# Gathering edge tiles instead of items in a four-layer graph network, with the first layer's second picks moved to ScalarE

**Profiler page.** One profiled execution on the slowest core, in us unless ns is written; L12 is line 12 of the kernel. 1 busy time (PEld: TensorE's weight loads), 2 busy tenths in 40 slices (PEclk: granted clock), 3 DMA queues, 4 the chain that ended last, 5 costly groups with the idle time before them and its releaser, 6 DMA issues. The chain is left out here.

```text
span 1869.5 us, 37035 instructions
## 1 busy us (share of the span) xinstructions
PE 1432.5 (77%) x8212; PEld 957.0 (51%) x8212; DVE 1389.8 (74%) x3708; ACT 756.6 (40%) x2366; POOL 1039.9 (56%) x1187
## 2 busy tenths in 40 slices
PE   1755528757777777787774688999999999999887
PEld 1644527533334333343343456677776777767642
DVE  4878877756555555555574876799999999999967
ACT  0422208541111111111143672465565655655555
POOL 3255500037777777777723707677777777777400
PEclk9555555677776788767767799999999999999995
DMA  4677710147777777777734436466767666667522
GB/s 103 191 173 191 190 45 8 43 147 228 220 230 219 223 223 219 227 220 220 216 109 88 111 94 167 127 195 191 196 191 197 193 192 192 193 189 199 146 76 87
DMA packets 329791, 311.61 MB, mean 167 GB/s; under 512 B 173044, under 2 KB 267150, under 8 KB 328741
## 3 DMA queue, kind: packets, MB, share of 16 engines
q1 hardware_dynamic: 268485, 168.81, 32.0%
q0 software_dynamic: 45328, 123.85, 23.9%
q10 hardware_dynamic: 15808, 17.04, 2.8%
HBM read 230.71 MB, written 78.75 MB: 166 GB/s over the span
## 5 line engine op out<-in xcount | busy, mean ns | idle before, releaser
L1929 POOL DMA_INDIRECT arena<-l_table,src_idx x440 | 465.1, 1057 | 218.0 <-issue 100.6
L1200 POOL DMA_INDIRECT arena<-gcn_table,src_idx x440 | 418.9, 952 | 295.7 <-POOLq L1065 157.4
L1305 PE MATMUL banks<-arena,onehot 128*128 128x272 f32 x880 | 374.1, 555 | 149.9 <-DVE onehot L1316 53.0
L1351 DVE TENSOR_TENSOR acc<-acc,banks 128x272 f32 x440 | 192.7, 438 | 224.2 <-PE banks L1305 218.9
L1305 PEld LDWEIGHTS banks<-arena,onehot 128*128 128x128 f32 x880 | 195.2, 254 | 299.8 <-issue 108.0
L2101 ACT ACTIVATE x<-banks 128x512 f32<-128x512 f32 (+1 forms) x233 | 138.1, 593 | 274.9 <-PE banks L2008 132.5
L1259 ACT ACTIVATE place_ring<-banks,ones 128x512 bf16<-128x512 f32 x110 | 75.6, 687 | 426.7 <-PE banks L1291 425.5
L2002 PE MATMUL banks<-xr_parts,place_ring 128*128 x1320 | 219.9, 276 | 15.6 <-DMA place_ring<-places_d 8.0
L2147 ACT ACTIVATE x<-arena,wbuf 128x64 f32<-128x64 f32 x880 | 222.3, 341 | 2.3 <-PE banks L2071 1.5
L2302 DVE TENSOR_TENSOR acc<-acc,banks 128x264 f32 x440 | 185.1, 421 | 26.5 <-DVE acc L2302 14.4
L2008 PE MATMUL banks<-arena,ident 128*128 128x260 f32 x660 | 200.1, 385 | 0.0
(11 more groups left out here) (394 smaller groups left out, 2352.2 us busy)
## 6 DMA issues: line engine op xcount, KB each, us to landing
onehots_d<-onehot SPq DMA_DIRECT2D x110, 256.0 KB, 2.6
onehot<-onehots_d SPq DMA_DIRECT2D x56, 256.0 KB
acc<-src_rows_d SPq DMA_DIRECT2D x110, 128.0 KB, 3.7
acc<-dst_rows_d SPq DMA_DIRECT2D x110, 128.0 KB, 4.2
places_d<-place_ring SPq DMA_DIRECT2D x110, 128.0 KB, 3.4
place_ring<-places_d SPq DMA_DIRECT2D x110, 128.0 KB
place_ring<-attr_parts_d SPq DMA_DIRECT2D x440, 32.0 KB
x<-onehots_d SPq DMA_DIRECT2D x54, 256.0 KB
```

The source lines that it names most:

```text
L1200: pool.indirect_dma_start(g_ring[:, t % RING, 0:FEAT], None, gcn_table, bass.IndirectOffsetOnAxis(ap=src_idx[:, t:t + 1], axis=0)).then_in ...
L1305: pe.matmul(bank[u % ACC_BANKS][:, 0:GCN_COLS], onehot[:, u, :], g_ring[:, u, :], start=True, stop=True).then_inc(summed1, 1)
L1351: dve.tensor_tensor(into, into, bank[t % ACC_BANKS][:, 0:GCN_COLS], ALU.add).then_inc(added1, 1)
L1929: pool.indirect_dma_start(slots[:, t % SLOTS, :], None, l3_table, bass.IndirectOffsetOnAxis(ap=src_idx[:, t:t + 1], axis=0)).then_inc(rows ...
```

**Starting point.**

| what | value |
|---|---|
| time, median of 3 runs | 1870.54 us (1870.22 to 1871.34) |
| profiled execution, its span | 1871.41 us, 1869.5 us |
| GpSimd busy over the span | 1039.9 us (56%) |
| TensorE busy over the span | 1432.5 us (77%) |
| VectorE busy over the span | 1389.8 us (74%) |
| first layer's pick loop | from 95 to 247 us |
| second layer's edge stage | from 393 to 956 us |
| granted clock of TensorE there, 500 to 700 us | 0.74 of full speed |

**Reference program.**

```python
h = jnp.maximum(_layernorm(x, axis=-1), 0.0)
x = x + L0(h, ...)   # e = leaky_relu(el[src] + er[dst]); softmax over each dst; sum of alpha * z[src]; gate
h = jnp.maximum(_layernorm(x, axis=-1), 0.0)
x = x + L1(h, ...)   # GCN: out = segment_sum(norm * (batch_norm(h) @ W)[src], dst); relu(out + bias)
...
x = x + L3(h, edge_index, edge_attr, ...)  # GATv2; its loops need segment_sum(edge_attr, dst)
```

**Patch.** Three parts. In the first layer, the second pick of a chunk (the destination's value, 12 columns) goes to a PSUM bank of its own, and ScalarE instead of VectorE copies it out. In the second layer, gathers and attribute loads run over the 416 edge tiles, into a ring of 32 rows; TensorE reads the ring slot of an item's edge tile from a table into registers, 20 at a time. The copy of the attributes into item order is gone. For the gathers by edge tile, the source table is loaded and turned (edges onto partitions) in the block of the segment maximum.

```diff
@@ first layer, picks
+                def keep_second(t, slot):
+                    act.wait_ge(vals_ready, t + 1)
+                    act.copy(er_picked[:, bass.ds(t * CHUNK, CHUNK), :].rearrange("p u k -> p (u k)"),
+                             bank[2 + slot][:, 0:CHUNK * 3]).then_inc(second_kept, 1)
...
+                def mask_and_keep(t, slot, rnd):
+                    keep_second(t - MASKS, slot % 2)
+                    mask(t, slot)
+                tile_loop(act, EDGE_CHUNKS - MASKS, MASKS, mask_and_keep, first=MASKS)
...
                         pe.wait_ge(picks_done, t - 1)
+                        hold(pe, "pe", second_kept, t - 1)
...
-                        ins = pe.matmul(bank[slot][:, CHUNK * VALS + u * 3:CHUNK * VALS + u * 3 + 3], place_ring[:, slot, 1, e],
+                        ins = pe.matmul(bank[2 + slot][:, u * 3:u * 3 + 3], place_ring[:, slot, 1, e],
...
-                    dve.tensor_copy(er_picked[:, bass.ds(t * CHUNK, CHUNK), :].rearrange("p u k -> p (u k)"),
-                                    bank[slot][:, CHUNK * VALS:CHUNK * VALS + CHUNK * 3]).then_inc(picks_done, 1)
@@ block of the first normalisation
-                def attrs(b):
-                    if b >= 2:
-                        pool.wait_ge(attrs_out[b - 2], 16)
-                    pool.indirect_dma_start(attr_stage[b % 2], None, io["edge_attr"],
-                                            bass.IndirectOffsetOnAxis(ap=group_i[:, b:b + 1], axis=0)).then_inc(attrs_in[b], 16)
-                attrs(0)
-                attrs(1)
...
@@ block of the segment maximum
+                sp.dma_start(src_rows_i, io["src_tiles"].rearrange("(b p) e -> p b e", b=BLOCKS)).then_inc(src_rows_in, 16)
...
+                pe.wait_ge(src_rows_made, 1)
+                for b in range(BLOCKS):
+                    ins = pe.transpose(bank[6][:, b * EDGE_BLOCK:(b + 1) * EDGE_BLOCK], src_rows_f[:, b, :], ident[0:EDGE_BLOCK, 0:EDGE_BLOCK])
+                ins.then_inc(src_turned, 1)
...
+                dve.tensor_copy(src_rows_f, src_rows_i).then_inc(src_rows_made, 1)
...
+                c.mark(dve.tensor_copy(edge_src, bank[6][:, 0:EDGE_TILES]))
@@ second layer, edge stage
-                for t in range(ITEMS):
-                    if t >= RING:
-                        pool.wait_ge(summed1, t - RING + 1)
-                    pool.indirect_dma_start(g_ring[:, t % RING, 0:FEAT], None, gcn_table,
-                                            bass.IndirectOffsetOnAxis(ap=src_idx[:, t:t + 1], axis=0)).then_inc(rows1_in[t % RING], 16)
+                for e in range(EDGE_TILES):
+                    if e >= RING:
+                        pool.wait_ge(summed1, e - RING + 1)
+                    pool.indirect_dma_start(edge_ring[:, e % ROWS_KEPT, 0:FEAT], None, gcn_table,
+                                            bass.IndirectOffsetOnAxis(ap=edge_src[:, e:e + 1], axis=0)).then_inc(rows1_in[e % RING], 16)
...
+                    if c < EDGE_TILES // CHUNK:
+                        at = c * CHUNK % ROWS_KEPT
+                        sp.dma_start(edge_ring[:, at:at + CHUNK, FEAT:GCN_COLS],
+                                     io["edge_attr"][c * CHUNK:(c + 1) * CHUNK, :].rearrange("u (e f) -> e u f", e=P)
+                                     ).then_inc(attrs_landed[slot], 16)
...
+                pe.wait_ge(slots_known, 1)
                 for t in range(ITEMS):
                     u = t % RING
+                    if t % G == 0:
+                        slots_at = item_tiles(pe, t, G, slot_of, ROWS_KEPT - 1)
...
-                    pe.wait_ge(rows1_in[u], 16 * (t // RING + 1))
+                    if t < EDGE_TILES:
+                        pe.wait_ge(rows1_in[u], 16 * (t // RING + 1))
...
-                    pe.matmul(bank[u % ACC_BANKS][:, 0:GCN_COLS], onehot[:, u, :], g_ring[:, u, :], start=True, stop=True
+                    pe.matmul(bank[u % ACC_BANKS][:, 0:GCN_COLS], onehot[:, u, :],
+                              edge_ring[:, bass.ds(slots_at[t % G], 1), :].rearrange("p a f -> p (a f)"), start=True, stop=True
                               ).then_inc(summed1, 1)
...
+                c.link(dve.tensor_scalar(slot_of, edge_of, ROWS_KEPT - 1, None, ALU.bitwise_and))
+                dve.sem_inc(slots_known, 1)
```

More of the change, by code:

```diff
@@ L185, in build @@
         src_rows_d = dram("src_rows_d", [ITEMS * P], BF16)
-        edge_attr_d = dram("edge_attr_d", [ITEMS * P, EDGE_DIM])
         attr_parts_d = dram("attr_parts_d", [PAIRS, P, ATTR_COLS], BF16)
@@ L211, in build @@
         lists_in = [sem(f"lists_in{b}", kept=True) for b in range(BLOCKS)]
-        attrs_in = [sem(f"attrs_in{b}", kept=True) for b in range(BLOCKS)]
-        attrs_out = [sem(f"attrs_out{b}", kept=True) for b in range(BLOCKS)]
         rows_ready = sem("rows_ready")
@@ L249, in build @@
         loc_b = lists[:, 1856:2112].bitcast(BF16).rearrange("p (b e) -> p b e", b=BLOCKS)
-        attr_stage = [work[3][0:IPB, :], flat(acc[:])[0:IPB, 0:2048]]
         item_least = sb("item_least", [IPB, 2, BLOCKS])
@@ L640, in _ @@
                 sp.dma_start(gate[:], io["gate"]).then_inc(l0_loads, 16)
[L642 to L645, removed]
                 sp.wait_ge(terms_made, 1)
@@ L655, in _ @@
                 sp.dma_start(a5[:], node_terms_d.rearrange("(k n) -> k n", k=TERMS)).then_inc(a5_out, 16)
-                for b in range(BLOCKS):
-                    sp.wait_ge(attrs_out[b], 16)
                 sp.wait_ge(l0_loads, 48)
@@ L688, in _ @@
                 pool.tensor_tensor(node_terms[:, 1, :], node_square, node_terms[:, 0, :], ALU.subtract).then_inc(terms_made, 1)
-                attrs(2)
-                attrs(3)
             @block.scalar
@@ L760, in build @@
         picks_done = sem("picks_done")
+        second_kept = sem("second_kept")
         reduced = sem("reduced")
@@ L780, in mask @@
                                    ).then_inc(masks_done, 1)
+                def keep_second(t, slot):
+                    act.wait_ge(vals_ready, t + 1)
+                    act.copy(er_picked[:, bass.ds(t * CHUNK, CHUNK), :].rearrange("p u k -> p (u k)"),
+                             bank[2 + slot][:, 0:CHUNK * 3]).then_inc(second_kept, 1)
                 for t in range(MASKS):
                     mask(t, t)
-                tile_loop(act, EDGE_CHUNKS - MASKS, MASKS, lambda t, slot, rnd: mask(t, slot), first=MASKS)
+                def mask_and_keep(t, slot, rnd):
+                    keep_second(t - MASKS, slot % 2)
+                    mask(t, slot)
+                tile_loop(act, EDGE_CHUNKS - MASKS, MASKS, mask_and_keep, first=MASKS)
+                for t in range(EDGE_CHUNKS - MASKS, EDGE_CHUNKS):
+                    keep_second(t, t % 2)
             @block.gpsimd
@@ L872, in pick @@
                     dve.tensor_tensor(picked[:, slot, :, :, :], bank[slot][:, 0:CHUNK * VALS].rearrange("p (u v n) -> p u v n", u=CHUNK, v=2),
-                                      tile_mask[:, mask_slot, :, :].unsqueeze(2).broadcast_to([P, CHUNK, 2, NODE_TILES]), ALU.mult)
-                    dve.tensor_copy(er_picked[:, bass.ds(t * CHUNK, CHUNK), :].rearrange("p u k -> p (u k)"),
-                                    bank[slot][:, CHUNK * VALS:CHUNK * VALS + CHUNK * 3]).then_inc(picks_done, 1)
+                                      tile_mask[:, mask_slot, :, :].unsqueeze(2).broadcast_to([P, CHUNK, 2, NODE_TILES]), ALU.mult
+                                      ).then_inc(picks_done, 1)
                 def add(t, slot):
@@ L906, in build, with _ @@
         top = logits[:, :, 1:2]
+        EDGE_BLOCK = EDGE_TILES // BLOCKS
+        src_rows_i = arena[0:EDGE_BLOCK, 9216:9216 + BLOCKS * P].bitcast(I32).rearrange("p (b e) -> p b e", b=BLOCKS)
+        src_rows_f = arena[0:EDGE_BLOCK, 9728:9728 + BLOCKS * P].rearrange("p (b e) -> p b e", b=BLOCKS)
+        edge_src = arena[:, 10560:10560 + EDGE_TILES].bitcast(I32)
+        src_rows_in = sem("src_rows_in")
+        src_rows_made = sem("src_rows_made")
+        src_turned = sem("src_turned")
         with nc.Block() as block:
+            @block.sync
+            def _(sp):
+                sp.dma_start(src_rows_i, io["src_tiles"].rearrange("(b p) e -> p b e", b=BLOCKS)).then_inc(src_rows_in, 16)
             @block.tensor
@@ L930, in _ @@
                 dve.sem_inc(masked0, 1)
+                dve.wait_ge(src_rows_in, 16)
+                dve.tensor_copy(src_rows_f, src_rows_i).then_inc(src_rows_made, 1)
                 segment_max_dve(dve, c, seg0, top, 1)
@@ L933, in _ @@
                 c.mark(dve.memset(sums_rhs[:, :, 3], 1.0))
+                dve.wait_ge(src_turned, 1)
+                c.mark(dve.tensor_copy(edge_src, bank[6][:, 0:EDGE_TILES]))
                 dve.wait_ge(exp0, 1)
@@ L1170, in build @@
         SPLIT_STEP = ITEMS // SPLITS
+        ROWS_KEPT = 32
+        edge_ring = arena[:, 0:ROWS_KEPT * GCN_COLS].rearrange("p (s f) -> p s f", s=ROWS_KEPT)
+        edge_of = keeps_row[:].bitcast(I32)
```

(27 more changed lines are left out.)

**Outcome.** The edit saved 0.67% of the run time.

The changed kernel took 1859.95 us (median of 8 runs, 1854.90 to 1862.48) where the kernel before, run beside it, took 1871.36 us: a ratio of 0.9933, with a 95% interval from 0.9921 to 0.9945, or about 12.5 us less.

A forecast was written before the change was run, and what follows sets the result against it. GpSimd's gather issue was taken to set the second layer's edge stage. Terms -6 +1 -2.4 -3 +1, called about -10 us, gave 1861 us, with a range of 1850 to 1868 us.

The forecast's parts named there:

- The main cause: Second layer's edge stage: GpSimd's gather issue sets it at 1.27 us each; 24 fewer gathers remove 30 us of GpSimd time.
- the tail: End of second layer's edge stage: last 24 items follow the last gather, about 1.0 us each, costing 24 us; stage gains 6.
- the copy: First layer's pick loop: 110 VectorE copies of 0.16 us go to ScalarE; 3 us counted of a possible 17.
- The slot loads: Second layer's edge stage: TensorE's register loads for the ring slot fall into its idle time.
- The way to the other side: Edge stage: slot loads keep TensorE at low clock, so it sets the stage; about 1890 us; slower by over 0.2%: 0.08.
- The slot table's cost at the start: Start of second layer's edge stage: the table's DMA and conversion delay the first matmul by perhaps 1 us.
- The attribute gathers ahead of the mask work: First normalisation's block: two attribute gathers ahead of GpSimd's mask work, which VectorE's scans await; 2.4 us come off the path.
- The turn of the source table: Block of the segment maximum: turning the source table there adds about 1 us.

**Why the prediction was right.**

The forecast was 1861 us, with a range from 1850 to 1868 us; the kernel took 1859.95 us instead of 1871.36 us. The main cause was named rightly, and two other terms, the tail and the copy, were mis-sized. (The terms of the forecast add up to -9.4 us, which it calls about -10.)

**The main cause: 24 gathers fewer on the engine that sets the edge stage, less a tail that the waits create.** GpSimd issues one indirect gather every 1.27 us, before the change and after it. 416 of them in place of 440 let the last one start 29.0 us sooner (forecast 30). In a run with 24 extra gathers put among them, each of 16 columns instead of 256, the last wanted gather started 31.4 us later and the kernel took 1882.86 us, where the kernel before, run beside it, took 1868.85 us: the price is a gather's issue on GpSimd, 0.944 us and a gap of 0.30 us, and not its bytes. Perfetto Trace Analysis, a page of the Trainium skill, says in its section "DMA Instruction — SWDGE (GPSIMD)" that the end of such an instruction in the profile is when its descriptors have been written, and not when the data have moved. By that, 0.95 us is descriptor work; the trace agrees in so far as it is not the moving of the data, since the gathers land 3.3 us after issue (median) and yet follow each other every 1.27 us.

**The tail: right in kind, too large in size.** Of the 29.0 us the stage kept 10.4. Still 440 items are multiplied and added, and item t waits for gather t, so that the last 24 run after all gathers: from the last gather to the next block it is 25.3 us instead of 6.7. The step that was mis-sized is the price of an item there: I put it at 1.0 us, from rows of 1.02 and 1.25 us an item near the end of the stage before. Both of these rows lie at a granted clock of 0.50, the lower of its two levels, and not only the second, as I had it. It measured 18.7 / 24 = 0.78 us. From 923 to 929 us, early in the tail, the clock was 0.50, TensorE was busy 5.72 of these 6 us, and four items took 4.13 us, as forecast. From 934 to 944 us the clock was 1.00, and the items came every 0.65 us, which is VectorE's pace: its additions, each waiting for the one before, started 0.65 us apart. That the clock and then VectorE set these two paces is read from the trace; no run varied them. The edge stage gained 10.4 us instead of the 5 that I had (6, less 1 for the slot table). That the tail comes from the waits alone is shown by the run in which each item waits for the gather of its own edge tile: with the same gathers and the same 440 items its stage took 536.4 us instead of 552.5, and the kernel 1839.63 us, 0.9849 of the kernel before.

**The slot loads.** The way to the other side was that register loads would hold TensorE at its low clock and make it set the stage. They did not: the gathers kept their 1.27 us, and TensorE's mean granted clock was 0.74 from 500 to 900 us, against 0.75 before. The slot table's cost at the start cannot be seen either: the first matmul came 404.80 - 392.32 = 12.5 us after the first gather, before the change 406.17 - 393.20 = 13.0 us.

**The attribute gathers ahead of the mask work.** Counted at 2.4 us; VectorE's first scan came 1.9 us sooner, and the pick loop with it. The block itself began 0.5 us later, by 41.52 instead of 41.01 us, which is the difference.

**The copy moved to ScalarE: wrong.** I counted 3 us for taking 110 copies of 0.16 us off VectorE. The loop took 153.8 us instead of 152.8. With only this part of the change put back, the copy on VectorE and the picks in their old bank, it took 153.1 us, and the kernel's ratio to the kernel before, 0.9926, cannot be told from 0.9933. The step that failed was to count a share of a busy time in a loop that a transfer paces. With the broadcast loads cut to 64 of 512 columns, and nothing else, the loop fell to 133.6 us: it waits for its rows. VectorE's busy time in the loop fell by 6.8 us when the copy left it, and its wait for the rows grew from 26.6 to 31.9 us.

**The turn of the source table: 0 instead of 1 us.** The block of the maximum took 34.49 us against 34.48. One of the two new copies went into a wait of VectorE for TensorE, which shrank from 1.27 to 0.69 us, the other before the exponentials.

By luck the errors nearly cancel: the stage gained 5 us more than forecast, the copy 4 less. About 1.0 us of the difference lies behind the edge stage, where nothing was changed; from run to run that stretch varies by more than this.

**What to carry to other kernels.**

When an engine that issues transfers one after another sets a stage, fewer transfers help by their issue time, but look at what waits for them by number: work left behind the last transfer comes back at the other engines' pace, and here a wait for the transfer really needed would have won 16 us more. Price such a tail at both levels of TensorE's clock, and ask which engine comes next: here it was 1.03 us an item at the lower level, and at the upper one VectorE's 0.65 us. Taking an instruction off an engine gained nothing in this loop, which a DMA paces; cut the transfer in a test run to see which of the two it is.

**What I had not expected of the hardware.**

An indirect gather of 128 rows of 16 columns kept GpSimd as long (0.944 us and 0.30 us before it) as one of 128 rows of 256 columns (0.946 us and 0.30 us).
